# Second query chunk in plain fp32, four buffers for the folds, last rows turned between gate products

### What is the reference?

```python
x = x + attn(layernorm(x))            # 16 heads of 128, 4 key/value heads, causal,
                                      # bias = sigmoid((x Wq) Wg) * ((x Wv) Wd), keys with bias <= 0 masked
x = x + cross(layernorm(x), ctx)      # 16 heads; q and k with rmsnorm; softmax(q k^T) v, then Wo
x = x + ffn(layernorm(x))             # 64 experts of 64, top 8 by softmax, all 64 computed;
                                      # silu(gate) * up, weighted, down; and a shared expert
```

### What does the change do?

The chunk ("wq", 1) is no longer split and is multiplied as plain fp32, as ("wq", 0) is, with its columns laid out likewise. Folds 2 and 3 go to staging buffers 0 and 3, and the second attention's query chunks move to other buffers. Near the end the last rows are turned between the two halves of one gate product, and `gates(2)` is called ahead of `share(0)` and `table()`. One `scores` and one `turn_item` change places.

```diff
@@ -39,25 +39,25 @@
 CHUNKS = ([("wq", g) for g in range(4)] + [("wk", 0), ("wvT", 0), ("wv", 0)] + [("wo", g) for g in range(4)]
-          + [("cwk", 0), ("ctx", 0), ("cwk", 1), ("fold", 0), ("fold", 1), ("fold", 2), ("fold", 3), ("cwq", 0), ("cwq", 1), ("fold", 4), ("fold", 5)]
-          + [("cwq", 2), ("cwq", 3), ("fold", 6), ("fold", 7)])
+          + [("cwk", 0), ("ctx", 0), ("cwk", 1), ("fold", 0), ("fold", 1), ("fold", 2), ("fold", 3), ("cwq", 0), ("cwq", 1)]
+          + [("fold", 4), ("fold", 5), ("cwq", 2), ("cwq", 3), ("fold", 6), ("fold", 7)])
...
 STAGES, LASTING = 8, 4
-SPLITS = [c for c in CHUNKS if c[0] not in ("wvT", "fold") and c != ("wq", 0)]
+SPLITS = [c for c in CHUNKS if c[0] not in ("wvT", "fold") and c not in (("wq", 0), ("wq", 1))]
 SPLIT = {c: i for i, c in enumerate(SPLITS)}
...
-                 ("wo", 2): 1, ("wo", 3): 2, ("cwk", 0): 3, ("cwk", 1): 4, ("ctx", 0): 5, ("cwq", 0): 2, ("cwq", 1): 3, ("cwq", 2): 0, ("cwq", 3): 1,
-                 ("fold", 0): 6, ("fold", 1): 7, ("fold", 2): 6, ("fold", 3): 7, ("fold", 4): 6, ("fold", 5): 7, ("fold", 6): 6, ("fold", 7): 7}
+                 ("wo", 2): 1, ("wo", 3): 2, ("cwk", 0): 3, ("cwk", 1): 4, ("ctx", 0): 5, ("cwq", 0): 1, ("cwq", 1): 2, ("cwq", 2): 0, ("cwq", 3): 3,
+                 ("fold", 0): 6, ("fold", 1): 7, ("fold", 2): 0, ("fold", 3): 3, ("fold", 4): 6, ("fold", 5): 7, ("fold", 6): 6, ("fold", 7): 7}
 OVER_KEYS = [("cwk", 1), ("ctx", 0)]
-LOWS_DVE = [(("wq", 1), 0), (("wq", 2), 0), (("wq", 3), 0), (("wk", 0), 0), (("wk", 0), 1), (("wv", 0), 0), (("wo", 0), 0), (("wo", 1), 0),
+LOWS_DVE = [(("wq", 2), 0), (("wq", 3), 0), (("wk", 0), 0), (("wk", 0), 1), (("wv", 0), 0), (("wo", 0), 0), (("wo", 1), 0),
             (("cwk", 0), 0), (("cwk", 0), 1), (("ctx", 0), 0), (("ctx", 0), 1)]
 LAST_LOW_DVE = {c: max([LOWS_DVE.index(x) + 1 for x in LOWS_DVE if x[0] == c], default=0) for c in SPLITS}
@@ -375,8 +375,8 @@
                         sp.wait_ge(sem["vd_parts_done"], 1)
-                    elif chunk == ("wq", 0):
-                        sp.wait_ge(sem["job_done"], JOB[("q", 1)] + 1)
+                    elif chunk in (("wq", 0), ("wq", 1)):
+                        sp.wait_ge(sem["job_done"], JOB[("q", 2 * g + 1)] + 1)
                     elif name == "fold":
                     else:
@@ -519,7 +519,7 @@
                 pool.wait_ge(sem["consts_set"], 1)
-                norm(0), norm(1), low("wq", 1), low("wq", 2), widen_gates(), low("wq", 3), low("wv", 0), low("wo", 0), low("wo", 1), low("wo", 2, [0])
+                norm(0), norm(1), low("wq", 2), widen_gates(), low("wq", 3), low("wv", 0), low("wo", 0), low("wo", 1), low("wo", 2, [0])
...
@@ -651,7 +651,7 @@
-                whole_rows(), job("rows1", 0), high(("wq", 1)), job("q", 0), high(("wq", 2)), job("q", 1), job("q", 2), high(("wq", 3)), job("q", 3)
+                whole_rows(), job("rows1", 0), job("q", 0), high(("wq", 2)), job("q", 1), job("q", 2), high(("wq", 3)), job("q", 3)
...
                 job("v", 0), job("v", 1), exp(0), job("fold", 0), exp(1), squares(0), job("fold", 1), p_hi(0)
@@ -909,7 +909,7 @@
-                stats(0), moments(0), stats(1), moments(1), rows(0), rows(1), second_rows(), job("rows1", 0), low("wq", 1), low("wq", 2), low("wq", 3)
+                stats(0), moments(0), stats(1), moments(1), rows(0), rows(1), second_rows(), job("rows1", 0), low("wq", 2), low("wq", 3)
...
@@ -995,11 +995,11 @@
                     else:
-                        chunk_loaded(pe, ("wq", 0))
+                        chunk_loaded(pe, ("wq", i // 2))
                     pe.wait_ge(sem["x_whole_ready"], 1)
                     bank_free(("q", i))
-                    w = stage(("wq", 0))[:, i * KT * TOK:(i + 1) * KT * TOK].rearrange("p (k n) -> p k n", k=KT)
+                    w = stage(("wq", i // 2))[:, i % 2 * KT * TOK:(i % 2 + 1) * KT * TOK].rearrange("p (k n) -> p k n", k=KT)
                     for j in range(2):
...
@@ -1214,7 +1214,7 @@
-                def whole_half(d, up, b):
+                def whole_half(d, up, b, pair=range(2)):
                     pe.wait_ge(sem["x_last_ready"], b + 1)
@@ -1223,7 +1223,7 @@
                     at = HALF if up else 0
-                    for j in range(2):
+                    for j in pair:
                         for kt in range(KT):
...
@@ -1283,20 +1283,20 @@
-                first_rows(0), first_rows(1), whole_query(0), whole_query(1), query(2), query(3), query(4), query(5)
+                first_rows(0), first_rows(1), whole_query(0), whole_query(1), whole_query(2), whole_query(3), query(4), query(5)
...
-                turn_item(4), output(6), turn_item(5), values(7), item(7), scores(8), output(7), turn_item(6), item(8), turn_item(7), scores(9)
+                turn_item(4), output(6), turn_item(5), values(7), item(7), scores(8), output(7), turn_item(6), item(8), scores(9), turn_item(7)
...
-                whole_half(0, False, 0), whole_half(0, True, 0), whole_half(1, False, 0), turn_rows("rows3", 1), logits(1), whole_half(0, False, 1)
-                whole_half(0, True, 1), whole_half(1, False, 1), ups(1), turn_weights(1), share(0), table(), gates(2), ups(2)
+                whole_half(0, False, 0), whole_half(0, True, 0), whole_half(1, False, 0, [0]), turn_rows("rows3", 1), whole_half(1, False, 0, [1]), logits(1), whole_half(0, False, 1)
+                whole_half(0, True, 1), whole_half(1, False, 1), ups(1), turn_weights(1), gates(2), share(0), table(), ups(2)
                     if i - LAG + 1 < TURNED_DUOS:
@@ -1338,7 +1338,7 @@
                     + chunks(by_rows(L0_xattn_Wk), 2, 2))
-    attn[0] = attn[0].reshape(P, KT, 2, TOK).transpose(0, 2, 1, 3).reshape(P, -1)
+    attn[:2] = attn[:2].reshape(2, P, KT, 2, TOK).transpose(0, 1, 3, 2, 4).reshape(2, P, -1)
...
     q, k = np.arange(P)[:, None], np.arange(P)[None, :]
```

### Where does the old version spend its time?

The page is one execution under the profiler, slowest core; times in us unless marked ns, Lnnn a source line. Parts: engine busy times, 40 slices in busy tenths (PEclk is TensorE's granted clock), DMA queues, the critical chain, the costliest instruction groups (busy, mean ns, idle before and its releaser), DMA issues.

```text
span 204.2 us, 4007 instructions; the slowest of 8 cores (201.0 to 204.2 us)
## 1 busy us (share of the span) xinstructions
PE 191.5 (94%) x1418; PEld 176.8 (87%) x1418; DVE 146.1 (72%) x275; ACT 132.5 (65%) x311; POOL 107.1 (52%) x103
## 2 busy tenths in 40 slices
PE   0699999979999999999999999899999999999994
PEld 0489889867889888888989999889999999999993
DVE  2421959995888774878778767678776885888761
ACT  2166787887978866679879655486665566654430
POOL 3164555843666388473842520747664665777200
PEclk9999999999999999999999999999999999999999
DMA  5999980279730000340000089608799999911001
GB/s 81 287 347 276 324 294 10 77 164 303 248 88 0 0 3 0 130 193 3 0 0 3 2 243 274 258 13 202 189 218 417 298 226 282 211 46 30 0 5 51
DMA packets 11077, 29.61 MB, mean 145 GB/s; under 512 B 1264, under 2 KB 5424, under 8 KB 11056
## 3 DMA queue, kind: packets, MB, share of 16 engines
q1 hardware_dynamic: 10912, 29.21, 49.0%
q10 hardware_dynamic: 144, 0.13, 0.2%
HBM read 29.01 MB, written 0.33 MB: 144 GB/s over the span
## 4 chain that ended last, share of the span: by engine, by line
PE 86%; DMA 7%; DVE 2%; ACT 2%; issue 1%; ACTq 0%; DVEq 0%
PE bank L119 21%; PE bank L120 20%; PE bank L121 20%; PE bank L1093 5%; DMA s_stage<-fold 5%; PE bank L1005 3%; PE bank L1177 3%; PE bank L1067 3%; PE bank L1107 3%; PE bank L1229 3%; DMA s_X<-x 2%; PE bank L1029 1%; ACT s_probs L575 1%; PE bank L961 1%; DVE s_stats L694 1%
## 5 line engine op out<-in xcount | busy, mean ns | idle before, releaser
L480 POOL TENSOR_TENSOR s_probs<-s_probs,s_rinv 128x512 f32<-128x512 f32 (+1 forms) x17 | 16.8, 990 | 21.1 <-DVE s_rinv L759 21.0
L486 POOL TENSOR_TENSOR s_item_rstd<-s_sums,s_neghalf 128x4 f32<-128x4 f32 x16 | 16.1, 1010 | 12.3 <-DVE s_sums L787 12.1
L638 ACT ACTIVATE s_silu<-bank 128x512 f32<-128x512 f32 x16 | 9.4, 596 | 18.8 <-PE bank L121 18.7
L119 PE MATMUL bank<-s_wdnH,s_innerL 128*128 128x256 f32 x64 | 18.2, 285 | 0.0
L120 PE MATMUL bank<-s_wdnL,s_innerH 128*128 128x256 f32 x64 | 18.1, 283 | 0.0
L121 PE MATMUL bank<-s_wdnH,s_innerH 128*128 128x256 f32 x64 | 18.1, 283 | 0.0
L853 DVE TENSOR_TENSOR bank<-s_act,s_shares 128x512 f32<-128x512 f32 x13 | 15.5, 1196 | 1.7 <-issue 1.7
L841 DVE TENSOR_TENSOR s_act<-bank,s_silu 128x512 f32<-128x512 f32 x16 | 11.0, 688 | 7.3 <-PE bank L121 7.3
L834 DVE TENSOR_TENSOR s_wdnL<-s_raw,s_wdnH 128x512 fp32r<-128x512 f32 x16 | 14.6, 910 | 1.1 <-ACT s_wdnH L616 1.1
L492 POOL TENSOR_TENSOR s_wgu3L<-s_raw,s_wgu3H 128x512 fp32r<-128x512 f32 x8 | 11.1, 1409 | 7.8 <-ACT s_wgu3H L609 7.8
L492 POOL TENSOR_TENSOR s_wgu2L<-s_raw,s_wgu2H 128x512 fp32r<-128x512 f32 x8 | 11.0, 1403 | 4.4 <-ACT s_wgu2H L609 4.4
(11 more groups left out here) (248 smaller groups left out, 744.4 us busy)
## 6 DMA issues: line engine op xcount, KB each, us to landing
s_raw<-experts SPq DMA_DIRECT2D x16, 768.0 KB, 13.2
s_stage<-attn SPq DMA_DIRECT2D x16, 512.0 KB, 8.4
s_stage<-fold SPq DMA_DIRECT2D x8, 384.0 KB, 5.9
s_shares<-weight_table SPq DMA_DIRECT2D x8, 384.0 KB, 10.9
s_stage<-attn SPq DMA_DIRECT2D x2, 256.0 KB, 5.3
s_stage<-ctx SPq DMA_DIRECT2D x1, 256.0 KB, 6.5
s_raw<-shared SPq DMA_DIRECT2D x1, 256.0 KB, 12.1
s_shares<-weight_table SPq DMA_DIRECT2D x2, 128.0 KB, 3.6
```

The costliest lines, as they stand in the source:

```text
L119: nc.tensor.matmul(out, ll, rh, start=start, stop=False, skip_group_check=True)
L480: nc.gpsimd.tensor_tensor(probs, probs, unit_slot("rinv", u)[:, heads_of(i)].unsqueeze(2).to_broadcast(list(probs.shape)), ALU.mult).then_ ...
L486: nc.gpsimd.tensor_tensor(item_slot("item_rstd", r), item_slot("sums", r), s["neghalf"][:], ALU.pow).then_inc(sem["item_rstd_ready"], 1)
```

### What were the times without the change?

| what | value |
|---|---|
| time, median of 3 runs | 204.64 us (204.32 to 221.47) |
| time of the profiled execution | 205.97 us |
| span of its slowest core (core 5) | 204.2 us (cores 201.0 to 204.2) |
| TensorE busy | 191.5 us, 94% |
| VectorE, ScalarE, GpSimd busy | 146.1, 132.5, 107.1 us |
| granted TensorE clock, mean | 1.00 on both dies |

### Did it help?

The edit cost 8.8% of the run time.

The changed kernel took 222.31 us, median of 4 runs (222.06 to 222.66), against 204.49 us before (204.32 to 221.47, 4 runs). The ratio of the compared runs is 1.0876, 95% interval 1.0855 to 1.0898: slower by 8.8%. All four runs of the changed kernel lost TensorE clock on some cores; of the four before, one took 221.47 us, and the comparison leaves that one out.

What follows compares the result with a forecast made beforehand. The prediction took TensorE to bound the kernel almost everywhere. Its terms, 0.6 - 1.0 - 0.7 = -1.1 us from 204.6 us, gave 203.5 us, between 201.8 and 205.6 us.

Steps and rivals of the forecast that it cites:

- strongest way to a slower kernel: At the second query chunk: slow starting rate lasts, products take 6.75 us instead of 2.9, kernel near 206.8 us; no separate chance.
- Plain in place of split at the start: Queries 2 and 3: eight plain fp32 products taking 3.5 us replace 24 split passes taking 2.9 us, costing 0.6 us.
- The worry that the slow rate of the start would last: Second query chunk's plain products might run at the first chunk's half rate, 6.75 us for eight, adding 3.9 us.
- The reading behind it: Another core completed records at 8 per microsecond, so the slow rate belongs to the start, not to plain fp32.
- The folds' waits: At fold transfers: fold 3's own buffer removes two TensorE waits, 1.7 us; softmax work limits the gain to 1.0 us.
- The order near the end: Last rows between gate products, duo 2's gates before first shares: hides most of 0.5 us and 0.4 us waits, gaining 0.7.

### Why was the prediction wrong?

The forecast was 203.5 us, between 201.8 and 205.6 us; 222.31 us were measured, against 204.49 us before.

**The main cause.** TensorE's granted clock fell to 0.81 between 17 and 19 us on four of the eight cores and stayed there until 176 to 179 us, in both traces of the changed kernel that show its 222 us. All 9 executions in the first measurement and in a second set of runs took 222 us and had mean clocks of 0.861 to 0.865 on two to six cores. The kernel before fell so in 3 of 17 beside them (one of the three is told by its time alone). In the profiled execution the cores that fell took 220.2 to 220.7 us and the others 202.0 to 202.6 us, with the same instructions. That difference of 18 us is the result; the work of the change is hardly in it, as the cores of the kernel before took 201.0 to 204.2 us. On a chip where no core fell for long, the changed kernel took 207.21 us against 206.15 us, a ratio of 1.0042 (1.0013 to 1.0072).

This is the step that failed: the forecast added up TensorE's work and waits at a full clock, had no term for a lower one, and its strongest way to a slower kernel, 206.8 us by a slow start, was another mechanism. The sign was in the times of before: three runs, of which one took 221.47 us beside 204.32 and 204.64. One run in three was already at the place where these nine runs of the changed kernel are. Leaving it out of the forecast left out the one event that could cost 8%.

**Which part of the change brings it.** The evidence points to the eight more plain fp32 products at the start, by counts and not by a test of them alone. On one chip the two kernels that begin with them fell in 8 of 9 runs: the changed kernel in 5 of 5, and one with all four query chunks plain in 3 of 4. The two kernels that don't fell in 7 of 23: the changed kernel with its second chunk split again in 5 of 10, the kernel before in 2 of 13. If all four had one rate, so uneven a division would come by chance in under 1% of cases (an estimate from these counts). The time of the fall fits: in every fallen core that was traced it began at 17 to 19 us, up to which the changed kernel differs from the kernel before only in that chunk, its products, its splits and when its buffer comes free; the fold buffers and the order near the end, which act from 30 us on, come too late to start it within an execution.

Three things limit this. The products are not needed for a fall, as the 7 of 23 show; none of those seven has a trace, so when their clock fell is not known. The fall does not wait for the end of the products: with all four chunks plain it came between 17 and 18 us, while they ran on until 20.6 us. And the kernel before with these products as its only change was never run on that chip.

**The chip decides as well.** On another chip the kernel before with only the second chunk plain fell in 1 of 10 runs, and the unchanged kernel before in 1 of 25; there the products only cost 0.42% (0.16 to 0.67%). Those two falls took a whole die, with mean clocks of 0.822 to 0.843 and times of 228.15 and 227.12 us, so they are not quite the same event. On a third chip the clock of the changed kernel went down on all eight cores, but for less than 20 us, and the kernel before lost clock in the same measure. What differs between these chips was not looked at. One reading is a limit that lies elsewhere on each chip, and to which the changed kernel stands nearer; no run shows it.

The Trainium skill, in TensorE: Matmul & The Clock Gate, section Seeing it yourself, tells of a peak-current limiter that takes a die to 13/16 of the clock when several of its cores run dense matmuls. The level agrees, 0.81 in the rows. Two things in the traces differ from it. It says that the whole die goes down, while cores 2 and 3 fell here and cores 0 and 1 of the same die held 1.00; on the two other chips whole dies did fall. And it says that the limit holds while the load lasts, while the clock came back near 177 us with TensorE as full as before, and on another chip near 24 us on one die and 33 us on the other. No run here measures a current.

**Plain in place of split at the start: 0.6 us more.** The step took eight plain products for 3.5 us in place of 2.9 us of split passes. It held, mis-sized by a little: from the first plain product to the fold of the deltas TensorE took 11.64 us before and 12.42 us after on core 0, 0.8 us more, and the products alone in the kernel before gave a ratio of 1.0042. The worry that the slow rate of the start would last was unfounded: 16 products (32 records) took 9.62 us on core 0 where 8 had taken 5.96. Before, then after:

```profile
7.82 5.96 PE L1005 MATMUL bank<-s_x_whole,s_stage 128*128 128x256 f32 x16 [0.61 <-DVE s_x_whole L718]
7.93 9.62 PE L1005 MATMUL bank<-s_x_whole,s_stage 128*128 128x256 f32 x32 [0.61 <-DVE s_x_whole L718]
```

The second eight thus took 3.7 us, near the 3.5 foreseen. The reading behind it was poor, though: it took a count of 8 records in one microsecond on another core for records completed in it. The count takes in records that only overlap that microsecond; at the full rate of 0.22 us a record no more than five can start in it.

**The folds' waits: 1.0 us kept of 1.7.** The step took two waits of TensorE for the transfer of a fold's weights, 1.7 us, and kept 1.0 us as the gain of giving folds 2 and 3 buffers of their own. The waits went, on every core. But the 1.7 us were the slowest core's. In the profile before, three of the eight cores had no wait for a fold's transfer, and the mean over the eight was 0.9 us. Buffers and the order near the end together gave a ratio of 0.9973 (0.9949 to 0.9997) with the second chunk split again, 0.6 us in place of the 1.7 us forecast for the two (1.0 and 0.7).

**The order near the end: 0.7 us.** The step took 0.7 us for hiding two waits, 0.5 us for the last rows and 0.4 us for the turned weights. It failed too. The two waits went as said, and one of 0.3 us before a turned item with them, but the changes of order made two of 0.7 us: 1.2 us gone against 1.4 us come, on core 0. With the gates of duo 2 ahead of the first shares, VectorE weighs duo 0 later and comes later to its copy of the last x behind it, for which the second shares wait. And with the turned item moved right ahead of the turn of the second rows, that turn waits for ScalarE to empty the bank. Core 0 of the changed kernel with the second chunk split again, at full clock, shows both:

```profile
PE bank L1249 <- DVE s_X L781: 0.8, 1, 0.8
PE bank L970 <- ACT s_q L552: 0.7, 1, 0.7
```

### What carries over to other kernels?

Look at every run of the kernel before, not only its median: one slow run among three, on a kernel whose TensorE is 94% busy, may be a fall of its clock, and a change of TensorE's work early on may make them more frequent, as the counts of 8 in 9 against 7 in 23 suggest here. Weigh such a chance as a term of its own: here 18 us against a sum of 1 us. Run before and after side by side on more than one chip: here the same kernel took 222 us on one and 207 us on another. And before a wait is booked as a gain, see on how many cores it is there, and who else stands behind the instruction that is moved.

### What did the runs show of the hardware?

- A granted clock of 0.81 that lasted 158 to 161 us (from 17 to 19 us until 176 to 179 us, in three profiled executions of two kernels), with TensorE equally dense at both ends, and on another chip the same level for 6 to 16 us. On one chip and in the first measurement it befell neighbouring cores together (2 and 3, 4 and 5, 6 and 7, or 0 and 1) while others of their die held 1.00; on the two other chips it befell whole dies.
- At 0.81 of the clock the split passes of 256 columns stood 0.13 us apart instead of 0.12, and eight records of the score products took 1.07 us instead of 0.89: the cores lost 11% of their pace over the stretch, not 19%.
- The first plain products ran at half rate, 0.84 us each (16 records in 6.75 us) against 0.44 later (four such records in 0.88 us). On the cores where the rate rose among these products, it did so at 11 to 16 us, though the row of the granted clock reads 1.00 there.
